# Normalised rows of pairs 2 and 3, and the root of pair 5, moved to ScalarE in a one-core decoder layer

## Chip, cores and metric

One core of one Trainium2 chip runs one program. The metric is the device time of one launch in microseconds (us), the median over several launches. TensorE does matrix products, VectorE and ScalarE work on 128 partitions at a time, GpSimd is a slower general engine that here also issues the indirect transfers, SyncE issues the other transfers. In the rows they are PE (PEld: its weight loads), DVE, ACT, POOL and SP.

## What is computed

A pre-norm decoder layer on 2,048 tokens of 128 features (32 sequences of 64), in three stages, each added to its input:

```python
x = x + attn(layernorm(x))                    # 16 heads, rotary positions, softmax
x = x + xattn(layernorm(x), ctx, ctx)         # 8 heads; decay matrix from gates, per-head norm
x = x + ffn(layernorm(x))                     # 8 experts, each token goes to the one with the largest logit

def layernorm(x): return (x - mean(x)) / sqrt(var(x) + 1e-5)

# ffn, for xn = layernorm(x):
top1 = argmax(xn @ gate_W + gate_b)
for e in range(8):
    mask = (top1 == e)
    h = gelu((xn * mask) @ W1[e] + b1[e])
    out = out + (h @ W2[e] + b2[e]) * mask
```

## The kernel before

The program for each engine is written out by hand, with semaphores between the engines; every engine takes its instructions strictly in order. The tokens are 16 tiles of 128 rows, in four groups of four tiles; two tiles are a pair (pairs 0 to 7, two to a group).

Self-attention comes first, then cross-attention pair by pair, then routing and the experts. In the cross-attention a pair p goes through stations that are spread over the following pairs' turns. In the turn of pair p, TensorE makes scores and decay logarithms, ScalarE their exponentials (`weights`), VectorE the product (`weigh`) and the keys of tiles further on (`decay_keys`, tile `d_lhs`); TensorE makes the heads of pair p-1, ScalarE their absolute normalisers and squares (`heads`), VectorE the variances (`scales`, tiles `x_n`, `h_sum`, `h_var`). GpSimd takes the root of `h_var` as a power of -0.5 (`root`, tile `h_scale`). In the turn of pair p also, VectorE applies the scales to the heads of pair p-2 (`group_norm`), GpSimd multiplies by the norm's weights and adds the residual (`add_heads`, L512 and L517), which gives the rows that enter the experts' stage (`x2`, the upper half of `srow`); VectorE takes their mean and variance (`z_stats`), GpSimd the root (`z_rstd`).

What follows differs by pair. Rows of pairs 0 to 3 are normalised by VectorE in the turn three pairs later (`z_normalise` of VectorE, L1193), turned by TensorE four pairs later (`turn_zn`), copied by ScalarE (`normed`), and multiplied by the gate's weights (`logits`). Rows of pairs 4 to 7 are turned unnormalised (`turn_rows`); the logits are multiplied by the root afterwards, and ScalarE normalises the rows as scale times row plus shift (`z_normalise` of ScalarE, L856), with the scale in `z_late` and the shift, -mean times scale, made by VectorE (`z_shift`, L1201, tile `z_move`). GpSimd takes the roots of pairs 4 and 5 into `z_late`; those of pairs 6 and 7 come from ScalarE's square root (tile `z_root`) and a reciprocal on VectorE.

When a group's logits are there, VectorE finds the expert of each token and a running count (`route`, L1207 to L1234), TensorE sums counts over tokens (`ranks`), VectorE makes the positions (`place`, tile `dest`), and GpSimd scatters the four tiles of the group into rows sorted by expert in HBM, one indirect transfer a tile (`scatter`, L531). A scatter waits for `dest`, for the rows and for the normalised rows of its group. SyncE reads sorted rows back once groups 0 to 2 are scattered; the experts' stage then runs over 23 tiles of sorted rows on TensorE, ScalarE and VectorE.

In the turn of pair 7 ScalarE loads the table of the square root (L824) and takes the root of `h_var` of pair 5 itself; behind the loop stand the rest of pairs 6 and 7, the shifts, the routing of groups 2 and 3, and the table of GELU (L870).

In the profile's rows `rot` also stands for the group norm's result and its product (`h_norm`, `h_out`), `q_part` for the squares of the heads, `xn_t` for the turned rows, `prob` and `prob_t` for the decay and its products, since these share memory.

Of the kernel before, what the change touches and what calls it, by code (L numbers as in the profile page):

```python
# [23 lines left out]
ACT = mybir.ActivationFunctionType  # L24
X = mybir.AxisListType.X

B, S, D = 32, 64, 128
P = 128
# [15 lines left out]
PAIRS = TILES // 2  # L44
# [73 lines left out]
def there(index):  # L118

    return not isinstance(index, int) or index >= 0  # L120
# [23 lines left out]
def build(nc, x, ctx_in, wq, bq, wk, bk, wv, bv, ig_w, ig_b, fg_w, fg_b, norm_w, gate_w, gate_b,  # L144
# [8 lines left out]
    with ctx:  # L153
        def sb(name, shape, dt=F32):
            return ctx.enter_context(nc.sbuf_tensor(name, shape, dt))
# [38 lines left out]
        srow = sb("srow", [P, TILES, ROW])  # L194
# [66 lines left out]
        z_var = sb("z_var", [P, 2, 2])  # L261
# [1 line left out]
        last_var = sb("last_var", [P, 2, 2])  # L263
        z_root = sb("z_root", [P, 2, 2])
        z_rstd = sb("z_rstd", [P, 2, 2])
        z_move = sb("z_move", [P, 4, 2])
        z_late = sb("z_late", [P, 4, 2])
        logit = sb("logit", [P, G, E])
        l_max = sb("l_max", [P, G])
        l_eq = sb("l_eq", [P, G, E])  # L270
# [155 lines left out]
        def _(pool):  # L426
# [108 lines left out]
            def pair(p, pp, last=False):  # L535

                if last:
                    scatter(0, (0, 1))
                if there(p - 2):
                    add_heads(p - 2, pp, p - 1, p - 1)  # L540
                if there(p - 1) and p < PAIRS - 2:
                    pool.wait_ge(h_var_ready, p)
                    root(h_scale[:, 1 - pp], h_var[:, 1 - pp], PH).then_inc(h_scale_ready, 1)
                if last:
                    scatter(0, (2, 3))
                    scatter(1, (0,))
                    add_heads(PAIRS - 1, 1, PAIRS, PAIRS - 1)
                if there(p - 2):
                    pool.wait_ge(z_var_ready, p - 1)
                    to = z_rstd[:, pp] if p < PAIRS - 2 else z_late[:, pp]  # L550
                    root(to, z_var[:, pp], 2).then_inc(z_rstd_ready, 1)


# [92 lines left out]
        def _(act):  # L646
# [150 lines left out]
            def normed(p, pp):  # L797
# [2 lines left out]
                act.wait_ge(zn_turned, p + 1)  # L800
                copy(zn_t[:, pp], zt_b[:, 256 * pp:256 * pp + 256]).then_inc(zn_t_ready, 1)

            def pair(g, pp, gates_of=None):
                p = 2 * g + pp
                for k in range(2):
                    t = 2 * pp + k
                    weights(g * G + t, t)
                    if gates_of is not None:
                        step = g * G + t
                        if step == 0:  # L810
                            ctx_copy(gates_of, source=zt_b)
                            a_copy(gates_of - 1)
                        if step == 1:
                            floor(gates_of - 1)
                        if step == 2:
                            yn_copy(gates_of, source=zt_b)
                        if step == 4:
                            soft_plus(gates_of)
                        if step == 6:
                            a_copy(gates_of)  # L820
                        if step == 7:
                            floor(gates_of)
                    if k == 1 and p == PAIRS - 1:
                        act.preload_act_table(ACT.Sqrt)  # L824
                        act.wait_ge(h_var_ready, p - 1)
                        nc.scalar.activation(h_root[:, 1], h_var[:, 1], ACT.Sqrt).then_inc(h_root_ready, 1)
                    if k == 1 and there(p - 1):
                        heads(p - 1, 1 - pp)
                    if k == 0 and there(p - 4):
                        normed(p - 4, pp)  # L830
                    if g + 1 < GROUPS and t < 3:
                        for part in (2 * t, 2 * t + 1):
                            operands(g + 1, part)

            soft_plus(GROUPS - 2)
            for g in range(2):
# [8 lines left out]
            def turned_rows(p):  # L845

                act.wait_ge(zn_turned, p + 1)
                pp = p % 2
                copy(zn_t[:, pp], last_zt_b if p == PAIRS - 1 else zt_b[:, 256 * pp:256 * pp + 256]).then_inc(zn_t_ready, 1)

            def z_normalise(p):

                act.wait_ge(z_move_ready, p - 3)
                for k in range(2):
                    row = srow[:, 2 * p + k]
                    nc.scalar.activation(row[:, 0:D], row[:, D:2 * D], ACT.Identity, bias=z_move[:, p - 4, k:k + 1],  # L856
                                         scale=z_late[:, p - 4, k:k + 1]).then_inc(zn_ready, 1)

            heads(q, 1)
            turned_rows(p - 2)  # L860
            for n in range(2):
# [3 lines left out]
            z_normalise(p - 2)  # L865
            turned_rows(p)
            turned_rows(q)
            act.wait_ge(z_var_ready, PAIRS)
            nc.scalar.activation(z_root[:], last_var[:], ACT.Sqrt).then_inc(z_root_ready, 1)
            act.preload_act_table(ACT.Gelu)  # L870
# [46 lines left out]
        def _(dve):  # L917
# [271 lines left out]
            def z_normalise(p, pp):  # L1189
                dve.wait_ge(z_rstd_ready, p + 1)  # L1190
                for k in range(2):
                    to = srow[:, bass.ds(2 * p + k, 1), 0:D].rearrange("p o d -> p (o d)")
                    V.tensor_scalar(to, x2(p, k), z_mv[:, pp, k, 0:1], z_rstd[:, pp, k:k + 1], ALU.subtract,  # L1193
                                    ALU.mult).then_inc(zn_ready, 1)

            def z_shift(a, b):

                dve.wait_ge(z_rstd_ready, b)
                a, n = a - 4, b - a
                mean = (z_mv if n == 1 else last_mv)[:, a % 2:a % 2 + n, :, 0]  # L1200
                V.scalar_tensor_tensor(z_move[:, a:a + n], mean, -1.0, z_late[:, a:a + n], ALU.mult, ALU.mult).then_inc(z_move_ready, n)  # L1201

            def route(g, source=logit_b):
# [3 lines left out]
                raw = source[:, 0:G * E].rearrange("p (t e) -> p t e", t=G)  # L1207
                if g >= 2:
                    dve.wait_ge(z_rstd_ready, 2 * g + 2)
                    rstd = z_late[:, 2 * g - 4:2 * g - 2].rearrange("p a t -> p (a t)")  # L1210
                    k = vl.add(V.tensor_tensor(logit[:], raw, rstd.unsqueeze(2).to_broadcast([P, G, E]), ALU.mult))
                    dve.wait_ge(vec_l, 6 * g + max(g - 2, 0) + k)
                    raw = logit[:]
# [48 lines left out]
            def pair(g, pp, gates_of=None, last=False):  # L1262
# [22 lines left out]
                if p == PAIRS - 1:  # L1285
                    dve.wait_ge(h_root_ready, 1)
                    V.reciprocal(h_scale[:, 1], h_root[:, 1]).then_inc(h_scale_ready, 1)
                if there(p - 2):
                    group_norm(p - 2, pp)
                if there(p - 3) and p < PAIRS - 1:  # L1290
                    z_normalise(p - 3, 1 - pp)
                if p == PAIRS - 1:
                    z_shift(p - 3, p - 2)
# [48 lines left out]
                n = vz.add(V.bn_aggr(last_mv[:, k // 2, k % 2], z_stat[:, k // 2, k % 2]))  # L1342
            vz.wait(dve, p, n)
            V.tensor_scalar(last_var[:], last_mv[:, :, :, 1], LN_EPS, None, ALU.add).then_inc(z_var_ready, 2)
            z_shift(p - 1, p)
            route(2)
            dve.wait_ge(z_root_ready, 1)
            V.reciprocal(z_late[:, 2:4], z_root[:]).then_inc(z_rstd_ready, 2)
            place(2)
            z_shift(p, p + 2)  # L1350
            route(3, source=last_logit_b)
# [506 lines left out]
```

## Time and profile before

| | |
|---|---|
| Median of 3 runs | 254.62 us (254.56 to 256.9) |
| The profiled execution | 255.75 us, span 253.9 us |
| TensorE busy | 215.9 us (85%) |
| VectorE busy | 181.1 us (71%) |
| GpSimd busy | 152.1 us (60%) |
| ScalarE busy | 134.0 us (53%) |
| Chain that ended last | PE 49%, DVE 25%, issue 11%, DMA 5%, ACT 4%, POOL 3% |

Busy shares are averages over the whole span. The cross-attention's pairs run up to about 176 us, the end of routing to about 200 us, the experts from there. In a row of the timeline the number in brackets is the idle time of the engine just ahead of the instruction, with the engine, tile and line that ended it where the profile names one.

### The profile page before, as it was taken

Reading aid. Unit: us, or ns where it says so; the run is one execution under the profiler, and the core shown is the slowest. Engines: PE = TensorE matmul, PEld = TensorE weight load, DVE = VectorE, ACT = ScalarE, POOL = GpSimd, SP = SyncE. Lnnn points to the kernel's source line nnn. Section 1 sums busy time; section 2 is a strip of 40 time slices with the busy share of each in tenths; the row PEclk is TensorE's granted clock in tenths of the full one; section 3 lists DMA queues with packets and bytes.
Section 4 is the critical chain, followed back from the end, with each engine's and each line's share of the span. In section 5 each row is a group of like instructions: output and inputs, shape, how many; then the busy total and the mean of one; then the engine's idle time right before and its main releaser. Section 6 shows DMA issues by size and latency. Waiting matters only on the chain.

```text
span 253.9 us, 6510 instructions
## 1 busy us (share of the span) xinstructions
PE 215.9 (85%) x1999; PEld 175.3 (69%) x1999; DVE 181.1 (71%) x537; ACT 134.0 (53%) x310; POOL 152.1 (60%) x163
## 2 busy tenths in 40 slices
PE   0876879899999999996999898967549599999991
PEld 0435558767887788785778687756444399999980
DVE  2768999989899898969665897998988433333320
ACT  2202375954445444864475756324362288888850
POOL 3248959325942695257324679847777347777763
PEclk9999999999999999999799999999658999999997
DMA  6699999979926993799200000003122633333100
GB/s 196 157 178 338 295 269 221 199 198 230 222 69 174 232 224 78 211 222 227 47 3 3 1 4 0 0 0 128 62 86 105 145 107 96 92 104 93 46 17 0
DMA packets 33712, 32.23 MB, mean 127 GB/s; under 512 B 6479, under 2 KB 30598, under 8 KB 33684
## 3 DMA queue, kind: packets, MB, share of 16 engines
q1 hardware_dynamic: 32180, 28.73, 48.8%
q0 software_dynamic: 1504, 3.16, 3.6%
q8 instruction: 14, 0.23, 0.4%
q14 instruction: 14, 0.11, 0.2%
HBM read 11.88 MB, written 20.46 MB: 127 GB/s over the span
## 4 chain that ended last, share of the span: by engine, by line
PE 49%; DVE 25%; issue 11%; DMA 5%; ACT 4%; POOL 3%; SPq 1%; POOLq 1%; ACTq 0%; DVEq 0%
PE bank L1442 42%; PE bank L1502 3%; DVE smax L1005 3%; DMA xall<-in_x 2%; DVE prob L1009 2%; DVE d_lhs L1259 2%; DMA sorted_rows<-srow,dest 2%; PE bank L1798 2%; DVE srow L954 1%; DVE srow L1193 1%; DMA yn_t_all<-sorted_rows 1%; POOL rot L443 1%; PE bank L1537 1%; ACT d_rhs L647 1%; DVE xn L972 1%
## 5 line engine op out<-in xcount | busy, mean ns | idle before, releaser
L1442 PE MATMUL bank<-k_slot,q_part 128*128 128x256 f32 x128 | 34.6, 394 | 3.4 <-DVE k_slot L1131 2.7
L656 ACT ACTIVATE prob<-prob 128x512 f32<-128x512 f32 x32 | 20.2, 630 | 32.2 <-DVE prob L1009 31.9
L630 POOL DMA_INDIRECT out<-v_blk,tile_token x23 | 22.8, 990 | 16.0 <-issue 11.2
L1427 DVE TENSOR_TENSOR v_blk<-bank,yn_t_all 128x128 f32<-128x128 f32 x23 | 6.7, 292 | 31.8 <-PE bank L1442 31.8
L882 ACT ACTIVATE prob<-bank,b_t 128x128 f32<-128x128 f32 x92 | 26.1, 365 | 6.3 <-PE bank L1442 6.2
L1005 DVE TENSOR_REDUCE smax<-bank 128x8 f32<-128x512 f32 x32 | 24.8, 774 | 2.6 <-PE bank L1442 2.5
L1442 PEld LDWEIGHTS bank<-k_slot,q_part 128*128 128x128 f32 x128 | 21.8, 189 | 6.4 <-issue 4.2
L1442 PEld LDWEIGHTS bank<-v_blk,prob_t 128*64 128x64 f32 x512 | 21.7, 137 | 6.2 <-issue 4.4
L1442 PE MATMUL bank<-w_sb,prob 128*128 x184 | 25.0, 279 | 1.1 <-ACT prob L882 1.1
L647 ACT ACTIVATE prob_t<-bank 128x512 f32<-128x512 f32 x32 | 17.5, 594 | 12.8 <-PE bank L1502 12.7
L1442 PE MATMUL bank<-v_blk,prob_t 128*64 128x18 f32 x512 | 23.3, 213 | 1.0 <-ACT prob_t L647 1.0
L1442 PEld LDWEIGHTS bank<-w_sb,prob 128*128 128x128 f32 x184 | 22.3, 192 | 1.6 <-issue 1.4
L1009 DVE TENSOR_TENSOR prob<-bank,smax 128x512 f32<-128x512 f32 x32 | 22.1, 692 | 1.7
L1502 PE MATMUL bank<-cst,prob 128*128 128x128 f32 x128 | 17.7, 275 | 2.3 <-ACT prob L656 2.3
L531 POOL DMA_INDIRECT sorted_rows<-srow,dest x16 | 15.9, 996 | 5.9 <-issue 4.9
L1442 PE MATMUL bank<-xn_t,w_t 128*128 128x512 f32 x32 | 18.1, 701 | 1.4 <-ACT xn_t L647 1.4
L1502 PEld LDWEIGHTS bank<-cst,prob 128*128 128x128 f32 x128 | 14.8, 141 | 5.0 <-ACT prob L656 3.5
L437 POOL TENSOR_TENSOR x_rstd<-x_var,cst 128x4 f32<-128x4 f32 x4 | 4.1, 1021 | 22.4 <-DVE x_var L1042 22.4
L786 ACT ACTIVATE prob<-bank 128x512 f32<-128x512 f32 x16 | 9.5, 595 | 15.1 <-PE bank L1442 15.0
L437 POOL TENSOR_TENSOR h_scale<-h_var,cst 128x16 f32<-128x16 f32 x5 | 14.5, 2905 | 4.8 <-DVE h_var L1163 4.8
L1442 PE MATMUL bank<-d_rhs,d_lhs 128*128 128x256 f32 x64 | 17.3, 395 | 0.0
L452 POOL TENSOR_TENSOR q_part<-rot,cst 128x512 f32<-128x512 f32 x15 | 15.4, 1041 | 1.4 <-DVE k_slot L1131 0.9
(213 smaller groups left out, 511.7 us busy)
## 6 DMA issues: line engine op xcount, KB each, us to landing
sorted_rows<-zeros SPq DMA_DIRECT2D x8, 2056.0 KB, 20.5
yn_t_all<-sorted_rows SPq DMA_DIRECT2D x23, 128.5 KB, 2.1
w_sb<-in_L_ffn_W SPq DMA_DIRECT2D x1, 2048.0 KB, 10.1
ctx_tok<-in_ctx SPq DMA_DIRECT2D x4, 256.0 KB, 3.0
ctx_v<-in_ctx SPq DMA_DIRECT2D x2, 512.0 KB, 8.8
xall<-in_x SPq DMA_DIRECT2D x1, 768.0 KB, 5.4
cst<-constants SPq DMA_DIRECT2D x1, 581.0 KB, 4.4
ctx_t_all<-in_L_ffn_b SPq DMA_DIRECT2D x1, 512.0 KB
```

The lines of the kernel that those rows point to most:

```text
L437: return nc.gpsimd.tensor_tensor(to, var, const("minus_half").to_broadcast([P, n]), ALU.pow)
L452: nc.gpsimd.tensor_tensor(q_part[:, 2 * t:2 * t + 2], q.unsqueeze(2).to_broadcast([P, 2, 4, S]), const("quarter").unsqueeze(1).unsqueeze(3 ...
L531: pool.indirect_dma_start(sorted_rows, bass.IndirectOffsetOnAxis(ap=dest[:, t:t + 1], axis=0), srow[:, t], None, bounds_check=E * REGION - ...
L630: pool.indirect_dma_start(out_rows, bass.IndirectOffsetOnAxis(ap=tile_token[:, s:s + 1], axis=0), f_out[:, s, :], None, bounds_check=TOK - ...
L647: copy = lambda o, i: nc.scalar.activation(o, i, ACT.Copy)
L656: nc.scalar.activation(prob[:, i % 4], prob[:, i % 4], ACT.Exp, scale=HD ** -0.5).then_inc(exped, 1)
L786: nc.scalar.activation(decay[:, t % 2], dl_b[t % 2][:], ACT.Exp).then_inc(decay_ready, 1)
L882: o = nc.scalar.activation(f_hid[:, s, f], bank[s % 2][:, f], ACT.Gelu, bias=b1_t[:, bass.ds(e * FC + c, 1)])
L1005: V.tensor_reduce(smax[:, u], src, X, ALU.max).then_inc(vec_p, 1)
L1009: V.tensor_tensor(prob[:, i % 4].rearrange("p (a k) -> p a k", k=S), src, smax[:, u].unsqueeze(2).to_broadcast([P, 8, S]), ALU.subtract).t ...
L1442: mm = lambda o, a, b, start=True, stop=True: T.matmul(o, a, b, start=start, stop=stop, skip_group_check=True)
L1502: o = T.transpose(tp[u % 2][:, c * P:(c + 1) * P], prob[:, u % 4, c * P:(c + 1) * P], ident)
```

## The change

VectorE no longer normalises the rows of pairs 2 and 3. In the turns of pairs 5 and 6 it makes their shift instead, ahead of the group norm, and ScalarE normalises the rows at the end of its part of the turn, by the function that it has for pairs 4 to 7. The roots of pairs 2 and 3, still GpSimd's, go into `z_late`, which has room for six pairs instead of four.

GpSimd no longer takes the root of pair 5, in the turn of pair 7. ScalarE takes its square root behind the copies of the last turned rows (tile `z_root_one`), and VectorE a reciprocal behind the variance of the last two pairs, ahead of the shift of pair 5.

```diff
@@ GpSimd, pair
-                if there(p - 2):
+                if there(p - 2) and not last:
                     pool.wait_ge(z_var_ready, p - 1)
-                    to = z_rstd[:, pp] if p < PAIRS - 2 else z_late[:, pp]
+                    to = z_rstd[:, pp] if p < 4 else z_late[:, p - 4]
                     root(to, z_var[:, pp], 2).then_inc(z_rstd_ready, 1)
@@ ScalarE
+            def z_normalise(p):
+
+                act.wait_ge(z_move_ready, p - 1)
+                for k in range(2):
+                    row = srow[:, 2 * p + k]
+                    nc.scalar.activation(row[:, 0:D], row[:, D:2 * D], ACT.Identity, bias=z_move[:, p - 2, k:k + 1],
+                                         scale=z_late[:, p - 2, k:k + 1]).then_inc(zn_ready, 1)
...
+                if p in (5, 6):
+                    z_normalise(p - 3)
...
             turned_rows(p)
             turned_rows(q)
+            act.wait_ge(z_var_ready, p)
+            nc.scalar.activation(z_root_one[:], z_var[:, 1], ACT.Sqrt).then_inc(z_root_ready, 1)
             act.wait_ge(z_var_ready, PAIRS)
             nc.scalar.activation(z_root[:], last_var[:], ACT.Sqrt).then_inc(z_root_ready, 1)
@@ VectorE
             def z_shift(a, b):
                 dve.wait_ge(z_rstd_ready, b)
-                a, n = a - 4, b - a
+                a, n = a - 2, b - a
...
+                if p in (5, 6):
+                    z_shift(p - 3, p - 2)
                 if there(p - 2):
                     group_norm(p - 2, pp)
-                if there(p - 3) and p < PAIRS - 1:
+                if there(p - 3) and p < 5:
                     z_normalise(p - 3, 1 - pp)
...
             V.tensor_scalar(last_var[:], last_mv[:, :, :, 1], LN_EPS, None, ALU.add).then_inc(z_var_ready, 2)
+            dve.wait_ge(z_root_ready, 1)
+            V.reciprocal(z_late[:, 3], z_root_one[:]).then_inc(z_rstd_ready, 1)
             z_shift(p - 1, p)
             route(2)
-            dve.wait_ge(z_root_ready, 1)
-            V.reciprocal(z_late[:, 2:4], z_root[:]).then_inc(z_rstd_ready, 2)
+            dve.wait_ge(z_root_ready, 2)
+            V.reciprocal(z_late[:, 4:6], z_root[:]).then_inc(z_rstd_ready, 2)
```

VectorE's order in the turn of pair 5, from the last keys to the statistics of pair 3's rows, before and then after (the line numbers differ by the lines that were put in; 1168 became 1173, 1155 became 1160):

```order
L1259 TENSOR_TENSOR d_lhs<-a_gate_t,cst 32x2x128
L1168 TENSOR_TENSOR rot<-bank,h_scale 128x256
L1193 TENSOR_SCALAR srow<-srow,z_mv,z_rstd 128x128 x2
L1155 SCALAR_TENSOR_TENSOR x_n<-x_abs,m_eps 128x16
L1158 TENSOR_REDUCE h_sum<-q_part 128x16
L1160 SCALAR_TENSOR_TENSOR x_n<-x_n 128x16
L1163 TENSOR_TENSOR h_var<-h_sum,x_n 128x16
L1180 BN_STATS z_stat<-srow 128x6 x2
```

```order
L1264 TENSOR_TENSOR d_lhs<-a_gate_t,cst 32x2x128
L1206 SCALAR_TENSOR_TENSOR z_move<-z_mv,z_late 128x2
L1173 TENSOR_TENSOR rot<-bank,h_scale 128x256
L1160 SCALAR_TENSOR_TENSOR x_n<-x_abs,m_eps 128x16
L1163 TENSOR_REDUCE h_sum<-q_part 128x16
L1165 SCALAR_TENSOR_TENSOR x_n<-x_n 128x16
L1168 TENSOR_TENSOR h_var<-h_sum,x_n 128x16
L1185 BN_STATS z_stat<-srow 128x6 x2
```

The two row normalisations behind the group norm (`rot<-bank,h_scale`) are gone, and a small shift stands ahead of it; the turn of pair 6 changes in the same way.

ScalarE's order from the heads of pair 4 to the table load in the turn of pair 7, before and then after (`prob<-bank` are the decay weights, `xn_t<-bank` the turned rows):

```order
L794 ACTIVATE x_abs<-bank 128x16
L795 ACTIVATE q_part<-bank 128x256
L786 ACTIVATE prob<-bank 128x512
L647 ACTIVATE xn_t<-bank 128x256
L786 ACTIVATE prob<-bank 128x512
L794 ACTIVATE x_abs<-bank 128x16
L795 ACTIVATE q_part<-bank 128x256
L786 ACTIVATE prob<-bank 128x512
L647 ACTIVATE xn_t<-bank 128x256
L786 ACTIVATE prob<-bank 128x512
L824 ACT_TABLE_LOAD
```

```order
L796 ACTIVATE q_part<-bank 128x256
L809 ACTIVATE srow<-srow,z_move,z_late 128x128 x2
L787 ACTIVATE prob<-bank 128x512
L648 ACTIVATE xn_t<-bank 128x256
L787 ACTIVATE prob<-bank 128x512
L795 ACTIVATE x_abs<-bank 128x16
L796 ACTIVATE q_part<-bank 128x256
L809 ACTIVATE srow<-srow,z_move,z_late 128x128 x2
L787 ACTIVATE prob<-bank 128x512
L648 ACTIVATE xn_t<-bank 128x256
L787 ACTIVATE prob<-bank 128x512
L833 ACT_TABLE_LOAD
```

Two rows now stand ahead of the weights of tile 12 and two ahead of those of tile 14.

## Rows read from the trace of the kernel before

**Rows 1.** Windows by stage: engines' busy us (x count), PE clock, DMA share, GB/s.
```profile
157.50:165.10 7.60, 7.03 (x84) 5.81 (x84) 6.97 (x26) 2.27 (x8) 6.45 (x5) 1.00 0.00 0
200.20:253.90 53.70, 47.01 (x390) 45.28 (x390) 15.63 (x67) 36.43 (x111) 33.19 (x46) 0.97 0.25 71
```

**Rows 2.** Chain of waits ahead of the experts: start us, us, what.
```profile
192.17 3.88 DMA sorted_rows<-srow,dest
```

**Rows 3.** Timeline of GpSimd at the tail: start us, us, instruction [idle before, releaser].
```profile
183.10 0.73 POOL L437 TENSOR_TENSOR z_late<-z_var,cst 128x2 f32<-128x2 f32 x1 [0.47 <-DVE z_var L1187]
...
188.34 0.97 POOL L531 DMA_INDIRECT sorted_rows<-srow,dest  x1 [0.69 <-ACT srow L856]
189.60 0.98 POOL L531 DMA_INDIRECT sorted_rows<-srow,dest  x1 [0.30 <-issue]
```

**Rows 4.** Timeline of VectorE at the tail: shift of pair 5, routing of group 2.
```profile
184.40 0.15 DVE L1201 SCALAR_TENSOR_TENSOR z_move<-z_mv,z_late 128x2 f32<-128x2 f32 x1
184.47 0.18 DVE L1211 TENSOR_TENSOR logit<-bank,z_late 128x32 f32<-128x32 f32 x1
...
186.51 0.17 DVE L1348 RECIPROCAL z_late<-z_root 128x4 f32<-128x4 f32 x1
...
187.32 0.16 DVE L1244 TENSOR_TENSOR dest<-rank_of,region 128x4 int32<-128x4 f32 x1
```

**Rows 5.** Timeline of VectorE in the turn of pair 5.
```profile
159.44 0.42 DVE L1259 TENSOR_TENSOR d_lhs<-a_gate_t,cst 32x256 f32<-32x256 f32 x1
159.89 0.42 DVE L1168 TENSOR_TENSOR rot<-bank,h_scale 128x256 f32<-128x256 f32 x1
...
162.42 0.49 DVE L1180 BATCH_NORM_STATS2 z_stat<-srow 128x6 f32<-128x128 f32 x2
```

**Rows 6.** Timeline of GpSimd in the turn of pair 5.
```profile
159.22 0.69 POOL L437 TENSOR_TENSOR z_rstd<-z_var,cst 128x2 f32<-128x2 f32 x1
160.49 0.73 POOL L512 TENSOR_TENSOR rot<-rot,nw 128x256 f32<-128x256 f32 x1 [0.57 <-DVE rot L1168]
161.40 0.72 POOL L517 TENSOR_TENSOR srow<-xall,rot 128x256 f32<-128x256 f32 x1 [0.18 <-POOL rot L512]
```

**Rows 7.** Timeline of VectorE in the turn of pair 6.
```profile
167.49 0.42 DVE L1168 TENSOR_TENSOR rot<-bank,h_scale 128x256 f32<-128x256 f32 x1
167.83 1.07 DVE L1193 TENSOR_SCALAR srow<-srow,z_mv,z_rstd 128x128 f32<-128x128 f32 x2
...
170.02 0.49 DVE L1180 BATCH_NORM_STATS2 z_stat<-srow 128x6 f32<-128x128 f32 x2
```

**Rows 8.** Timeline of ScalarE in the turn of pair 7 and the tail.
```profile
171.16 0.60 ACT L786 ACTIVATE prob<-bank 128x512 f32<-128x512 f32 x1 [1.34 <-PE bank L1442]
171.77 1.28 ACT L824 ACT_TABLE_LOAD   x1
...
179.03 0.87 ACT L856 ACTIVATE srow<-srow,z_move,z_late 128x128 f32<-128x128 f32 x2
...
184.53 0.20 ACT L869 ACTIVATE z_root<-last_var 128x4 f32<-128x4 f32 x1 [0.73 <-DVE last_var L1344]
```

**Rows 9.** Timeline of TensorE in the turn of pair 7.
```profile
168.95 0.44 PE L1673 MATMUL bank<-cst,srow 128*128 128x128 f32 x2 [0.55 <-DVE srow L1193]
```

**Rows 10.** Timeline of VectorE: routing of group 0, then the turn of pair 7.
```profile
164.94 0.14 DVE L1230 TENSOR_SCALAR region<-l_idx 128x4 f32<-128x4 f32 x1
...
171.55 1.29 DVE L1147 TENSOR_TENSOR prob_t<-bank,prob 128x512 f32<-128x512 f32 x2
173.31 0.25 DVE L1287 RECIPROCAL h_scale<-h_root 128x16 f32<-128x16 f32 x1 [0.47 <-ACT h_root L826]
...
176.20 0.66 DVE L1230 TENSOR_SCALAR region<-l_idx 128x4 f32<-128x4 f32 x1
...
176.88 0.17 DVE L1155 SCALAR_TENSOR_TENSOR x_n<-x_abs,m_eps 128x16 f32<-128x16 f32 x1
```

**Rows 11.** Timeline of GpSimd in the turn of pair 7.
```profile
176.10 0.73 POOL L517 TENSOR_TENSOR srow<-xall,rot 128x256 f32<-128x256 f32 x1 [0.18 <-POOL rot L512]
```

More of the change, by code:

```diff
@@ L265, in build @@
         z_rstd = sb("z_rstd", [P, 2, 2])
-        z_move = sb("z_move", [P, 4, 2])
-        z_late = sb("z_late", [P, 4, 2])
+        z_move = sb("z_move", [P, 6, 2])
+        z_late = sb("z_late", [P, 6, 2])
+        z_root_one = sb("z_root_one", [P, 2])
         logit = sb("logit", [P, G, E])
@@ L849, in turned_rows @@
                 copy(zn_t[:, pp], last_zt_b if p == PAIRS - 1 else zt_b[:, 256 * pp:256 * pp + 256]).then_inc(zn_t_ready, 1)
[L851 to L857, printed above, removed]
             heads(q, 1)
@@ L1209, in route @@
                     dve.wait_ge(z_rstd_ready, 2 * g + 2)
-                    rstd = z_late[:, 2 * g - 4:2 * g - 2].rearrange("p a t -> p (a t)")
+                    rstd = z_late[:, 2 * g - 2:2 * g].rearrange("p a t -> p (a t)")
                     k = vl.add(V.tensor_tensor(logit[:], raw, rstd.unsqueeze(2).to_broadcast([P, G, E]), ALU.mult))
```

## The prediction

> **What bounds the kernel now.** I read the windows by stage first. After 200.2 us TensorE is busy for 47.0 of 53.7 us and its work there is not touched [rows 1]; so a change ahead of it is worth what it moves the start of that stage. Next the chain of waits: the last stage starts when the rows of the first 12 tiles have been scattered, and the last of those issues stands at 192.17, with 3.88 us to its landing [rows 2]. The four issues of group 2 begin at 188.34 and follow each other, so the end moves with 188.34. The row there has 0.69 us idle ahead of it [rows 3]; the positions of group 2 (`dest`) are done at 187.32 + 0.16 = 187.48 [rows 4], 0.86 us earlier. I take that as the wait that ends last. So the question is how much earlier VectorE comes to `dest` of group 2.
>
> Between 157.5 and 165.1 VectorE is busy for 6.97 of 7.60 us [rows 1], and it looks like the bound. But see what it waits for. In pair 5 the group norm ends at 159.89 + 0.42 = 160.31, GpSimd multiplies from 160.49, adds from 161.40 to 162.12, and only then can the statistics of these rows start; they start at 162.42 [rows 5, 6]. So VectorE reaches the statistics only 0.30 us after GpSimd is through: the row normalisation of the pair before, which stands between the two, lies almost wholly inside the time in which VectorE would wait for GpSimd.
>
> **The change, part by part.** *Two normalisations leave VectorE* (pairs 2 and 3, two rows each, at 160.23 and 167.83, both 1.07 us a pair; the second stands in [rows 7]). A shift `z_move` comes in for each, ahead of the group norm: 0.15 us, with the next operation 0.07 us behind it [rows 4].
>
> Pair 5: the keys end at 159.44 + 0.42 = 159.86 [rows 5], but the shift needs the root of pair 2, which GpSimd ends at 159.22 + 0.69 = 159.91 [rows 6]. Behind the waiting shift stand the group norm, and behind that GpSimd's multiplication. The hand-over lies between nothing and the 0.18 us of the group norm to GpSimd; I take 0.10. The shift starts at 160.01, the group norm at 160.08 and ends at 160.50. From its end to the statistics it takes 162.12 - 160.31 = 1.81 and a hand-over of 0.18, which is 1.99. The statistics start at 162.49 where they now start at 162.42: +0.07 (-0.03 to +0.15). The 1.07 us that left VectorE have become a wait for GpSimd's sum. Routing group 0 stands behind, and moves as much.
>
> Pair 6: the group norm at 167.49 [rows 7] comes 0.07 later by that, and 0.07 later by the second shift, whose root has long been there: 167.63, end 168.05, statistics at 170.04 in place of 170.02: +0.02 (-0.08 to +0.10).
>
> *ScalarE gets the rows.* Two rows took 0.87 us [rows 8]. For pair 3: shift at 167.56, done 167.71, hand-over 0.05 (as from the normalised row, 167.83 + 1.07 = 168.90, to TensorE at 168.95 [rows 7, 9]), rows done at 168.63, TensorE's turn at 168.68: 0.27 us before the 168.95 of now (0.19 to 0.37). Behind that turn stand the scores of tile 15, ScalarE's weights of tile 15 (171.16), the table load (171.77, 1.28 us) and the root for which VectorE waits 0.47 us at 173.31 [rows 8, 9, 10]. So this wait shrinks to 0.20, and VectorE goes on 0.27 us earlier. The rows also stand ahead of the weights of tiles 12 and 14 in ScalarE's queue. Tile 14's then end at about 168.63 + 0.60 = 169.23, and VectorE uses them from 171.55 [rows 10]: cover of 2.3 us, cost nothing; without it 0.87 us a pair.
>
> *Routing of group 1.* Here VectorE meets GpSimd. `region` takes 0.66 us from 176.20 and ends at 176.86, where the same operation took 0.14 in group 0; GpSimd's addition runs from 176.10 to 176.83 [rows 10, 11]. So a VectorE operation is held until GpSimd's is nearly over. GpSimd's place hangs on the positions of group 0, thus on pair 6 (+0.02), not on the 0.27. The next VectorE operation, `x_n` at 176.88, reads two tiles of SBUF; freed 0.14 before 176.86, it starts at 176.72 + 0.02, that is 0.14 earlier. Bounds: 0.27 earlier where nothing holds it, no gain where it is held to the addition's very end. I take 0.14, since the row shows the hold.
>
> The Trainium skill ("SBUF — State Buffer", section "Who interferes with whom") says that VectorE with two SBUF inputs, or in a two-port mode, and a GpSimd operation that reads SBUF exclude each other, whoever comes first, for the whole instruction. The `region` row agrees in that it ends with the addition. By this rule part of the 1.07 us was waiting too, which `x_n2` would do instead; by the rows alone it is work that leaves; the sum is the same by both, as the statistics wait for GpSimd.
>
> *Root of pair 5.* GpSimd loses 0.73 us and a wait of 0.47 at 183.10 [rows 3]. It comes to group 2 some 1.2 us earlier and waits there for `dest`: worth nothing while `dest` comes last; at most the 0.39 by which 0.69 exceeds the usual 0.30 between issues (189.60 [rows 3]). ScalarE's new root fits into the 0.73 us that it idles ahead of 184.53 [rows 8]. VectorE gets a reciprocal ahead of the shift at 184.40, and the shift and the logits wait for it: 0.17 us [rows 4] and a hand-over of 0.03, +0.20 (0.17 to 0.30). This lies on the path, with no cover.
>
> **Sum.** -0.14 carried to the tail (the +0.02 of pair 6 is in it), +0.20 there: +0.06 us. The profiled execution took 255.75 us (span 253.9); it would take 255.8. The median of the runs is 254.62; the same difference gives 254.7.
>
> **The rivals.** *The lock is dodged (faster).* 0.27 us earlier, the last operations of the routing get through before GpSimd's addition takes the port; then the stall of 0.66 - 0.14 = 0.52 us falls away too: -0.27 - 0.52 + 0.20 = -0.59, 254.0; with the 0.39 on GpSimd's side 253.6. For: the order of arrival seems to decide. Against: an operation that goes first holds GpSimd up, and `x_n` then meets the addition. In a sentence beside it: by the skill's page named above, whoever issues first has the port, which is what would make this so.
>
> *The lock bites harder (slower).* Place: the same routing. If two of VectorE's operations of about 0.16 us (the size of `dest` [rows 4]) get in ahead of GpSimd's multiplication and addition, these end 0.32 later, and `x_n` follows: -0.14 + 0.32 + 0.20 = +0.38, 255.0. With a third one (0.16) and the upper bounds of the shifts (+0.08) and of the reciprocal (+0.10) it is +0.72, 255.3. It is slower than before as soon as the addition ends more than 0.14 us later than now. Against: GpSimd came first in the rows.
>
> *VectorE is the bound all the way.* Then 2 x (1.07 - 0.07) - 0.20 = 1.8 us are gained, 252.8. Its busy share speaks for it; the statistics that need GpSimd's sum speak against.
>
> *It only moves work*: nothing on the path changes but the reciprocal, 254.8; this lies within the likeliest.
>
> **How the numbers follow.** Likeliest (254.4 to 254.9): 0.57, with the last rival in it. Dodged: 0.20. Harder: 0.18. VectorE bound: 0.05. The range 253.7 to 255.3 leaves out the last case and the ends of the two before it. About 1% (2.5 us) is what a measurement of this kernel can tell from no change; only the VectorE case comes near it, so faster 0.03, within 0.95, slower 0.02.
>
> **What would show it.** In the profile after: statistics of pairs 5 and 6 idle behind GpSimd's addition by 0.7 us or more, at about 162.5 and 170.0; TensorE's turn of pair 3 near 168.7 and the reciprocal of `h_scale` near 173.0; `x_n` near 176.7; `dest` of group 2 near 187.5; GpSimd's first issue of group 2 waiting over 1 us, at 188.4. The prediction is wrong if the statistics follow the sums on VectorE with no wait, if the scatter of group 2 moves without `dest`, or if the last stage itself changes length.

## The result, and the profile after

The changed kernel takes 254.2 us in the median of 20 runs (252.2 to 255.77), the kernel before 256.29 in 20 runs beside them (254.1 to 259.67): ratio 0.9926, 95% interval 0.9904 to 0.9947. That is 1.9 us less (1.4 to 2.5), where +0.06 was forecast. The profiled execution took 254.7 us with a span of 252.6, against 255.75 and 253.9: 1.3 us of span are gone. Some executions are slow (over 1.5% above the fastest of their kernel): ratios here and below leave them out, medians and ranges do not, and the trace of the copy of the changed kernel (below) is of one, so no reading rests on it alone.

The page of the changed kernel, busy time and the chain that ended last by engine; both are nearly those of before:

```profile
PE 215.4 (85%) x1999; PEld 175.0 (69%) x1999; DVE 179.5 (71%) x536; ACT 135.5 (54%) x315; POOL 151.4 (60%) x162
...
PE 48%; DVE 23%; issue 10%; POOL 6%; DMA 5%; ACT 4%; SPq 1%; POOLq 1%; ACTq 0%; DVEq 0%
```

The windows that answer to [rows 1], same columns:

```profile
157.50:165.10 7.60, 7.02 (x84) 5.80 (x83) 6.17 (x25) 3.34 (x10) 6.71 (x6) 1.00 0.00 0
...
198.80:252.60 53.80, 47.09 (x390) 45.36 (x390) 15.99 (x69) 36.31 (x111) 33.18 (x46) 0.98 0.26 74
```

The last stage starts earlier and has kept its length. Between 157.5 and 165.1 VectorE has 0.80 us less to do (6.17 for 6.97) and ScalarE 1.07 more; the stage does not end sooner by that. VectorE's timeline after the change, in answer to [rows 4, 5, 7, 10], shows why:

```profile
162.40 0.49 DVE L1185 BATCH_NORM_STATS2 z_stat<-srow 128x6 f32<-128x128 f32 x2 [0.74 <-POOL srow L518]
...
169.93 0.49 DVE L1185 BATCH_NORM_STATS2 z_stat<-srow 128x6 f32<-128x128 f32 x2 [0.75 <-POOL srow L518]
...
172.96 0.25 DVE L1292 RECIPROCAL h_scale<-h_root 128x16 f32<-128x16 f32 x1 [0.20 <-ACT h_root L835]
...
176.13 0.65 DVE L1160 SCALAR_TENSOR_TENSOR x_n<-x_abs,m_eps 128x16 f32<-128x16 f32 x1
...
184.14 0.16 DVE L1353 RECIPROCAL z_late<-z_root_one 128x2 f32<-128x2 f32 x1
184.34 0.16 DVE L1206 SCALAR_TENSOR_TENSOR z_move<-z_mv,z_late 128x2 f32<-128x2 f32 x1
...
187.20 0.16 DVE L1249 TENSOR_TENSOR dest<-rank_of,region 128x4 int32<-128x4 f32 x1
```

The time that left VectorE has become a wait for GpSimd's sum ahead of both statistics (0.74 and 0.75 us), which start at 162.40 and 169.93 where they started at 162.42 and 170.02 [rows 5, 7]. At the tail `dest` of group 2 ends at 187.36, 0.12 us earlier than before [rows 4]. GpSimd's timeline, last three scatters of group 1 and all four of group 2, in answer to [rows 3]:

```profile
182.57 1.02 POOL L532 DMA_INDIRECT sorted_rows<-srow,dest  x1 [0.19 <-issue]
183.89 0.97 POOL L532 DMA_INDIRECT sorted_rows<-srow,dest  x1 [0.30 <-issue]
185.16 0.97 POOL L532 DMA_INDIRECT sorted_rows<-srow,dest  x1 [0.30 <-issue]
188.21 0.98 POOL L532 DMA_INDIRECT sorted_rows<-srow,dest  x1 [2.08 <-ACT srow L809]
189.50 0.97 POOL L532 DMA_INDIRECT sorted_rows<-srow,dest  x1 [0.31 <-issue]
190.78 0.97 POOL L532 DMA_INDIRECT sorted_rows<-srow,dest  x1 [0.30 <-issue]
192.05 0.98 POOL L532 DMA_INDIRECT sorted_rows<-srow,dest  x1 [0.30 <-issue]
```

Group 2 is issued 0.12 us earlier than before (192.05 for 192.17), as `dest` is. Only group 1's three come much earlier, by about 1.5 us; the last of them stood before at

```profile
186.67 0.97 POOL L531 DMA_INDIRECT sorted_rows<-srow,dest  x1 [0.30 <-issue]
```

So the other 1.2 us must lie behind the last issue. The chain of waits, after:

```profile
192.05 3.23 DMA sorted_rows<-srow,dest
...
196.00 2.82 DMA yn_t_all<-sorted_rows
```

and the second of these lines before (the first is [rows 2]):

```profile
196.76 3.44 DMA yn_t_all<-sorted_rows
```

The first products of the experts, before and then after:

```profile
200.41 1.06 PE L1442 MATMUL bank<-q_part,rot_a 128*128 128x128 f32 x8
```

```profile
199.11 1.16 PE L1451 MATMUL bank<-q_part,rot_a 128*128 128x128 f32 x8
```

The last scatter lands in 3.23 us instead of 3.88 (-0.65), and the read of the sorted rows that waits for it takes 2.82 instead of 3.44 (-0.62). With -0.12 for the issue, +0.01 from the landing to the read's start and +0.08 from its end to the experts' first product the sum is -1.30, the whole difference of the spans.

### The profile page after: what moved, and what is told of

Same layout as the page of the kernel before. It is cut to its first block, busy times and chain, and to the rows that moved or that the text cites. A ratio compares the mean times of both kernels' runs of the same rounds, so it can differ in the third digit from the quotient of the medians.

```text
span 252.6 us, 6513 instructions
## 1 busy us (share of the span) xinstructions
PE 215.4 (85%) x1999; PEld 175.0 (69%) x1999; DVE 179.5 (71%) x536; ACT 135.5 (54%) x315; POOL 151.4 (60%) x162
## 4 chain that ended last, share of the span: by engine, by line
PE 48%; DVE 23%; issue 10%; POOL 6%; DMA 5%; ACT 4%; SPq 1%; POOLq 1%; ACTq 0%; DVEq 0%
PE bank L1451 42%; PE bank L1511 3%; DVE smax L1010 3%; DMA xall<-in_x 2%; DVE prob L1014 2%; POOL h_scale L438 2%; PE bank L1807 2%; DVE srow L959 1%; DMA sorted_rows<-srow,dest 1%; DVE d_lhs L1264 1%; POOL rot L444 1%; PE bank L1546 1%; DMA yn_t_all<-sorted_rows 1%; ACT d_rhs L648 1%; DVE xn L977 1%
## 5 line engine op out<-in xcount | busy, mean ns | idle before, releaser
L462 POOL TENSOR_TENSOR k_slot<-rot,cst 128x512 f32<-128x512 f32 x15 | 15.4, 1041 | 0.5 <-POOL rot L444 0.5
```

What stands on the lines that cost most here:

```text
L462: nc.gpsimd.tensor_tensor(k_slot[:, :, c], rot[:, 1, c].unsqueeze(1).to_broadcast([P, 4, P]), const("slot").unsqueeze(2).to_broadcast([P, ...
```

## The experiments

What is read from every trace is the **distance** from GpSimd's first scatter to the experts' first product (before 200.41 - 172.68 = 27.73 us, after 199.11 - 172.59 = 26.52), since the work ahead starts up to 4 us earlier in one run than in another, and the landings of group 2's scatters. The first scatter of all stands, before and then after, at

```profile
172.68 1.21 POOL L531 DMA_INDIRECT sorted_rows<-srow,dest  x1 [0.79 <-issue]
```

```profile
172.59 1.21 POOL L532 DMA_INDIRECT sorted_rows<-srow,dest  x1 [0.79 <-issue]
```

The medians are told too, but a plain copy of the kernel before gave 0.9971, so a single ratio decides little.

**Which part of the change does it.** The root alone, into the kernel before:

```diff
@@ GpSimd, pair
-                if there(p - 2):
+                if there(p - 2) and not last:
@@ ScalarE, behind the copies of the last turned rows
+            act.wait_ge(z_var_ready, p)
+            nc.scalar.activation(z_root_one[:], z_var[:, 1], ACT.Sqrt).then_inc(z_root_ready, 1)
@@ VectorE, behind last_var
+            dve.wait_ge(z_root_ready, 1)
+            V.reciprocal(z_late[:, 1], z_root_one[:]).then_inc(z_rstd_ready, 1)
...
```

> The kernel before with only the root of pair 5 moved (ScalarE's root, VectorE's reciprocal, no root on GpSimd in the turn of pair 7); VectorE still normalises pairs 2 and 3. Theory A (backlog: group 1's last three scatters leave earlier, the transfer queue is empty when group 2 starts, its rows land sooner): group 1's last scatter is issued about 185.4 instead of 186.67, the last scatter of group 2 lands in about 3.2 us instead of 3.88, the experts start about 0.5 to 1 us earlier although dest of group 2 comes 0.2 us later; time 0.5 to 2 us below the kernel before. Theory B (the gain comes from the normalisations leaving VectorE): 0.2 us slower than before, landing still 3.9. Theory C (landing times differ by chance from one execution to the next): no difference from before beyond the reciprocal, landing anywhere between 3 and 4.

and the rows alone, the changed kernel with the root left to GpSimd:

```diff
-                if there(p - 2) and not last:
+                if there(p - 2):
@@ ScalarE and VectorE
-            act.wait_ge(z_var_ready, p)
-            nc.scalar.activation(z_root_one[:], z_var[:, 1], ACT.Sqrt).then_inc(z_root_ready, 1)
...
-            V.reciprocal(z_late[:, 3], z_root_one[:]).then_inc(z_rstd_ready, 1)
...
```

> The change without its root of pair 5: ScalarE normalises pairs 2 and 3, GpSimd still takes the root of pair 5 ahead of group 1's last three scatters. Theory A: dest of group 2 comes 0.3 us earlier, group 1's last scatter about 186.4, landing of group 2's last scatter still 3.8 to 4.0; time 0.2 to 0.4 us below before. Theory B: almost the whole gain, 1.5 to 2.4 us below before. Theory C: 0.3 below before.

The root alone has the distance 26.76 and a last landing of 2.9 us, the rows alone 27.65 and 3.8: in the traces the root does it. The medians are 254.91 and 255.5 beside 255.77, ratios 0.9999 (0.9968 to 1.003) and 1.0024 (0.9985 to 1.0063); the first does not show the microsecond that its trace shows, and 0.5 to 2 us had been expected of it. In that trace TensorE's idle products (the loop of `mm` on `bank[2]`, whose result nobody uses) ended last, not the rows:

```profile
189.89 8.76 PE bank L1447 x14
```

They end at 198.65, the first product follows at 199.21; so part of what the earlier landing gives is not used there. The same 14 take 7.69 us in the trace of the changed kernel, and 9.22 in that of its copy (below), where they also end last.

**Is it GpSimd's place or its work?** Two kernels put a power of the same size back into the changed kernel, on a tile that nobody reads: one where the root stood, ahead of group 1's last three scatters, one behind them.

```diff
@@ e3: GpSimd, pair
+                if last:
+                    pool.wait_ge(z_var_ready, p - 1)
+                    root(spare[:, 0], z_var[:, pp], 2)
@@ e4: GpSimd, behind the loop
             scatter(1, (1, 2, 3))
+            pool.wait_ge(z_var_ready, PAIRS - 2)
+            root(spare[:, 0], z_var[:, 1], 2)
```

> The change, with the power that GpSimd lost put back at its old place, ahead of group 1's last three scatters, waiting for the same variance, but writing a spare tile that nobody reads. VectorE's and ScalarE's work is that of the change. Theory A: the gain goes: group 1's last scatter at 186.4 to 186.5, landing of group 2's last scatter 3.8 to 4.0, time within 0.3 us of the kernel before. Theories B and C: as the change, 1.3 to 2.4 us below before.

> The same added power as in the run with it ahead, but behind group 1's last three scatters, in the 2.08 us in which GpSimd waits for dest of group 2. Theory A: as the change: landing of group 2's last scatter 3.1 to 3.4, time as the change, 1.3 to 2.4 us below before; GpSimd's extra work itself costs nothing here. If GpSimd's work as such were what costs time (its port, its sequencer), this run would lose as much as the one with the power ahead.

GpSimd's timeline with the power ahead:

```profile
181.32 0.73 POOL L439 TENSOR_TENSOR spare<-z_var,cst 128x2 f32<-128x2 f32 x1 [0.47 <-DVE z_var L1196]
...
184.91 0.97 POOL L533 DMA_INDIRECT sorted_rows<-srow,dest  x1 [0.30 <-issue]
186.69 0.97 POOL L533 DMA_INDIRECT sorted_rows<-srow,dest  x1 [0.80 <-ACT srow L813]
```

and with it behind:

```profile
184.63 0.98 POOL L533 DMA_INDIRECT sorted_rows<-srow,dest  x1 [0.30 <-issue]
185.62 0.76 POOL L439 TENSOR_TENSOR spare<-z_var,cst 128x2 f32<-128x2 f32 x1
187.71 1.04 POOL L533 DMA_INDIRECT sorted_rows<-srow,dest  x1 [1.33 <-ACT srow L812]
```

Ahead, the gap between the two groups' issues is 1.78 us and the distance 27.60, as before the change; behind, it is 3.08 and 26.24, although GpSimd does the same work. So by the traces it is not GpSimd's 0.73 us that count, but how early group 1's scatters are issued. The medians do not tell the two kernels apart: 255.02 and 254.81, ratios 0.9969 (0.9934 to 1.0004) and 0.9974 (0.994 to 1.0008), where 1.3 to 2.4 us below the kernel before had been expected of the second.

**The backlog of scatters.** If early scatters help only because group 2 then finds no backlog of earlier ones, the kernel before must get short landings too when group 2 is held back. Two powers on a spare tile do that:

```diff
             scatter(1, (1, 2, 3))
+            pool.wait_ge(z_var_ready, PAIRS - 2)
+            root(spare[:, 0], z_var[:, 1], 2)
+            root(spare[:, 1], z_var[:, 1], 2)
...
```

> The kernel before with two powers of GpSimd more (on a spare tile) between the scatters of group 1 and those of group 2, which holds group 2's four issues back by 0.7 to 1.1 us. Theory A (transfers are worked off in order at about 1.1 us each, so that group 2 queues behind group 1): the hold is paid back by shorter landings: 3.6 to 3.9 us for the first and 3.0 to 3.3 for the last in place of 4.5 and 3.9; the last rows land within 0.3 us of where they landed without the hold, and the distance from the first scatter to the first products stays within 0.4 of 27.7. Theory C, and any in which landing does not depend on what was issued before: landing as in the kernel before, distance 28.4 to 28.8, time 0.7 to 1.1 us slower.

Beside it ran plain copies of both kernels:

> The kernel before once more, unchanged, for a second trace. Theory A (backlog): the landings around group 2 repeat: 4.5 to 5.0 us for group 1's last scatter, 4.4 to 4.8 for the first of group 2, 3.8 to 4.1 for its last; the experts' first products start 27.5 to 27.9 us after the first scatter's issue (27.73 in the first trace). Theory C (chance): landing of the last one anywhere between 2.8 and 4.1, and the distance between 26.2 and 27.8. Time: same as before.

> The change once more, unchanged. Theory A: landing of group 2's four scatters 2.8 to 3.4 us, first products 26.2 to 26.8 us after the first scatter's issue (26.52 in the first trace); time 1 to 2.4 us below before. Theory C: landing anywhere between 2.8 and 4.1, and the distance between 26.2 and 27.8.

GpSimd's timeline with group 2 held back, and then the chain of that kernel:

```profile
186.29 0.97 POOL L532 DMA_INDIRECT sorted_rows<-srow,dest  x1 [0.30 <-issue]
187.27 1.41 POOL L438 TENSOR_TENSOR spare<-z_var,cst 128x2 f32<-128x2 f32 x2
188.86 1.04 POOL L532 DMA_INDIRECT sorted_rows<-srow,dest  x1 [0.18 <-issue]
```

```profile
192.75 3.25 DMA sorted_rows<-srow,dest
196.70 2.93 DMA yn_t_all<-sorted_rows
```

Counted from the first scatter, the last issue comes 192.75 - 172.32 = 20.43 us later, against 191.91 - 172.45 = 19.46 in the copy of before: held back by 0.97. The distance is no longer for it, 27.54 against 27.97: the landing (3.2 us for 3.8) and the read (2.93 for 3.71) give the hold back. Ratio 0.9999 (0.9965 to 1.0034), the copy of before 0.9971 (0.9938 to 1.0004), that of after 0.9898 (0.9861 to 0.9935).

The view of one line's instructions gives the landings of group 2's four issues. Before:

```profile
DMA to landing us min/median/max: 3.9/4.2/4.5
```

After:

```profile
DMA to landing us min/median/max: 3.1/3.2/3.4
```

All kernels of this document together (the gap is from the issue of group 1's last scatter to that of group 2's first; landings from the view of DMA issues, one issue at a time):

| kernel | gap us | landing of group 1's last | of group 2's first | of group 2's last | distance us |
|---|---|---|---|---|---|
| before | 1.67 | 4.8 | 4.5 | 3.9 | 27.73 |
| copy of before | 1.66 | 4.9 | 4.6 | 3.8 | 27.97 |
| rows alone | 1.66 | 5.0 | 4.8 | 3.8 | 27.65 |
| power ahead | 1.78 | 5.0 | 4.4 | 4.1 | 27.60 |
| before, group 2 held | 2.57 | 4.4 | 3.3 | 3.2 | 27.54 |
| after | 3.05 | 4.1 | 3.1 | 3.2 | 26.52 |
| copy of after | 3.06 | 4.5 | 3.1 | 3.0 | 26.94 |
| root alone | 3.07 | 4.4 | 3.0 | 2.9 | 26.76 |
| power behind | 3.08 | 4.3 | 3.0 | 2.8 | 26.24 |
| reciprocal early (below) | 2.93 | 4.1 | 3.0 | 2.7 | 25.97 |
| before, 8 idle products (below) | 1.65 | 5.5 | 5.2 | 4.8 | 28.51 |
| before, 6 idle products (below) | 1.65 | 5.0 | 5.1 | 4.4 | 28.29 |
| after, 8 idle products (below) | 3.06 | 4.8 | 3.5 | 3.6 | 27.34 |
| after, 6 idle products (below) | 3.07 | 4.6 | 3.6 | 3.3 | 26.58 |

Gaps up to 1.78 give a first landing of 4.4 to 5.2, gaps from 2.57 on 3.0 to 3.6, whichever kernel it is. The last four rows come from a chip of their own, with somewhat longer landings. In the kernel before group 1's last scatter, issued at 186.67, lands at 191.47, and group 2's at 192.84, 193.90, 194.99 and 196.05 (issue plus landing): about 1.1 us apart although they are issued 1.28 apart. That is what a backlog looks like that shortens by only 0.2 us a scatter: four scatters do not clear it, a pause of some 2.5 us does. The scatters of groups 0 to 2 count up one semaphore, so the landings come in the order of issue by the way they are counted; only the last, for which the read waits, is surely the scatter's own.

Where the time goes is another question. The windows behind the last issue of group 2 (columns as in [rows 1]), before (issue at 192.17) and then after (192.05):

```profile
193.70:194.25 0.55, 0.55 (x3) 0.31 (x2) 0.48 (x5) 0.12 (x1) 0.55 (x1) 1.00 0.67 239
194.25:194.98 0.73, 0.73 (x3) 0.25 (x3) 0.66 (x4) 0.68 (x2) 0.42 (x2) 1.00 0.00 0
```

```profile
193.58:194.13 0.55, 0.55 (x3) 0.25 (x2) 0.48 (x5) 0.12 (x1) 0.55 (x1) 1.00 0.67 239
194.13:194.86 0.73, 0.73 (x3) 0.31 (x2) 0.66 (x4) 0.68 (x2) 0.42 (x2) 1.00 0.00 0
```

In both kernels the packets that the profile records for this scatter move some 1.5 us after its issue and are through by 194.25 and 194.13. They are not held back. The landing follows 1.80 us later before (196.05) and 1.15 us after (195.28): the 0.65 us lie between the recorded packets and the landing, and what happens there no run shows. The Trainium skill ("DMA: Bandwidth & Descriptors", section "Two DMAs through the same engine are not ordered") says that descriptors in one queue of a transfer engine start in order but are pipelined, with reading and writing in separate queues. No run here shows the two sides apart.

**TensorE's clock.** The copy of before shows something that the one trace of before does not. TensorE, first products of the experts, and the windows (columns as in [rows 1]):

```profile
199.22 0.30 PE L1798 MATMUL bank<-cst,yn_t_all 128*128 128x128 f32 x1 [1.58 <-DMA yn_t_all<-sorted_rows]
...
200.42 1.92 PE L1442 MATMUL bank<-q_part,rot_a 128*128 128x128 f32 x8
```

```profile
199.00:201.00 2.00, 1.15 (x5) 0.99 (x6) 0.80 (x4) 0.00 (x0) 0.58 (x2) 0.74 0.89 222
201.00:203.00 2.00, 2.00 (x12) 2.00 (x11) 0.55 (x3) 0.45 (x2) 0.73 (x2) 0.50 0.18 47
```

The clock falls to 0.50 (1.2 of 2.4 GHz) after TensorE has waited 1.58 us for the rows and then 0.64 more; the first eight products take 1.92 us. In the trace of before they take 1.06 at a clock of 1.00 after waits of 1.48 and 0.79. From the first product to the end of the span it is 254.8 - 200.42 = 54.4 us here and 253.9 - 200.41 = 53.5 there, 0.9 us less. To see whether the wait does it, one idle product more (or fewer: 6), in either kernel:

```diff
-            for _ in range(7):
+            for _ in range(8):
```

> The kernel before with eight instead of seven idle products (512 columns each, result unused) that TensorE runs ahead of the experts. Theory K (a second part of the gain: where TensorE waits long for the rows after these products, as the kernel before does, its granted clock can fall to the lower level at the start of the experts, as in its second trace, and cost over 1 us): the added product takes 0.85 to 1.1 us out of that wait, no stretch from 199 to 205 us has a clock of 0.5; time 0.3 to 1 us below before. Theory A alone: nothing is gained, since the rows come no sooner: within 0.3 us of before.

> The kernel before with six instead of seven idle products ahead of the experts, so TensorE waits about 1 us longer for the rows. Theory K: the clock falls at the start of the experts in most executions, the first products there take 0.35 to 0.4 us each instead of 0.28, time 0.5 to 1.5 us above before. Theory A alone: no change, within 0.3 us of before.

> The change with eight instead of seven idle products ahead of the experts. In the change's two traces TensorE waited 1.1 us for the rows in one and not at all in the other, where the idle products ended last. If the products now bind, they take back 0.3 to 1 us: first products 27.0 to 27.8 us after the first scatter's issue in place of 26.5 to 26.9, time 0.3 to 1 us above the change, 0.5 to 1.5 below before. If the rows always come last: as the change.

> The change with six instead of seven idle products. Where the idle products ended last, 0.3 to 0.6 us are won (first products 26.2 to 26.6 us after the first scatter's issue); under theory K the wait for the rows, 2 us where it was 1.1, brings the fall of the clock back in some executions, which costs over 1 us in these. Time within 0.5 us of the change, 1 to 2.4 below before.

The kernel before with 6 idle products, TensorE and the windows:

```profile
197.54 1.04 PE L1798 MATMUL bank<-cst,yn_t_all 128*128 128x128 f32 x2 [3.10 <-DMA yn_t_all<-sorted_rows]
198.43 2.08 PE L1442 MATMUL bank<-q_part,rot_a 128*128 128x128 f32 x8
```

```profile
197.00:199.00 2.00, 1.33 (x4) 0.93 (x5) 0.85 (x4) 0.00 (x0) 0.45 (x1) 0.64 0.99 243
199.00:201.00 2.00, 2.00 (x12) 2.00 (x11) 0.34 (x3) 0.28 (x2) 0.86 (x2) 0.51 0.36 57
```

and with 8:

```profile
199.56 0.58 PE L1798 MATMUL bank<-cst,yn_t_all 128*128 128x128 f32 x2 [0.44 <-DMA yn_t_all<-sorted_rows]
200.31 1.16 PE L1442 MATMUL bank<-q_part,rot_a 128*128 128x128 f32 x8 [0.17 <-DVE q_part L1409]
```

| idle products | before: median, ratio | after: median, ratio |
|---|---|---|
| 6 | 258.67, 1.003 (0.9999 to 1.0061) | 255.63, 0.9881 (0.9814 to 0.9948) |
| 7 | 257.62 | not run on this chip |
| 8 | 256.68, 0.9972 (0.9944 to 1.0) | 255.63, 0.9901 (0.9864 to 0.9938) |

With 6 the wait is 3.10 us and the clock falls to 0.51; with 8 it is 0.44 and the clock stays at 1.00. From the first product to the end it is 54.8 and 53.7 us. (The idle products take 7.09 us with 6, 7.76 with 7 in the trace of before and 10.11 with 8, so these waits differ by more than one product.) The kernel before gains 2.0 us in the median from 6 to 8, 1.5 by the ratios. The ratios of the kernel after with 6 and 8 lie within each other's intervals, and no fall shows in its four traces. The mean clock of each execution fits this: in the kernel before it is 0.938 or lower in 7 of 12 executions with 6 products, in 10 of 25 with 7 and in none of 12 with 8, and in none of the 14 of the kernel after. But it is a mean over the whole execution, 0.944 in the trace with 6, so it does not show where the clock fell.

With 8 in both kernels 1.05 us are left between the medians (256.68 to 255.63), 1.8 between the ratios, and 28.51 - 27.34 = 1.17 between the distances. With 6 in both, where the traces show the fall in the kernel before only, it is 3.04 and 3.8, and 1.71 between the distances. An estimate of the clock's share of the gain is what the eighth product takes out of the kernel before, 257.62 - 256.68 = 0.94 by the medians and 0.7 by the ratio; since the interval of that ratio reaches 1.0, it is indicated, not shown. The execution in which the clock fell with 6 products was the fastest of its 12 (256.1), as its work ahead was early.

**A shorter tail still.** The reciprocal that the change put on the path, made earlier:

```diff
@@ ScalarE
             turned_rows(p)
-            turned_rows(q)
             act.wait_ge(z_var_ready, p)
             nc.scalar.activation(z_root_one[:], z_var[:, 1], ACT.Sqrt).then_inc(z_root_ready, 1)
+            turned_rows(q)
@@ VectorE: ahead of the last variance instead of behind it
+            dve.wait_ge(z_root_ready, 1)
+            V.reciprocal(z_late[:, 3], z_root_one[:]).then_inc(z_rstd_ready, 1)
             vz.wait(dve, p, n)
@@ VectorE, turn of pair 5: the shift stands behind the group norm
...
```

> The change with its two costs on VectorE taken off: ScalarE takes pair 5's root ahead of the last copy and VectorE its reciprocal ahead of the aggregation of the last two pairs, and in the turn of pair 5 the shift stands behind the group norm. Theory A: dest of group 2 comes 0.15 to 0.35 us earlier relative to the first scatter's issue than in the change (14.77 us there), landings 2.8 to 3.4, first products 26.0 to 26.5 us after the first scatter's issue; time 0.1 to 0.4 us below the change, too little for the runs to tell.

The distance is 25.97, the shortest of all; the median is 253.94 and the ratio 0.9963 (0.9931 to 0.9994), with the copy of after at 254.38 and 0.9898 beside it. The two measures disagree, so it is not shown to beat the changed kernel.

## Why the prediction was wrong

*Two normalisations leave VectorE*: held. Statistics of pairs 5 and 6 were put at 162.49 and 170.04 and start at 162.40 and 169.93, idle 0.74 and 0.75 us behind GpSimd. The rival in which VectorE is the bound all the way falls with that.

*ScalarE gets the rows*: held. TensorE's turn was put at 168.68, the wait for the root at 0.20 with VectorE going on at 173.04:

```profile
168.60 0.44 PE L1682 MATMUL bank<-cst,srow 128*128 128x128 f32 x2 [0.21 <-ACT srow L809]
```

It starts at 168.60, the wait is 0.20 and the reciprocal starts at 172.96.

*Routing of group 1*: the mechanism held, the size was off. `x_n` was to start 0.14 us earlier, at 176.74. It starts at 176.13 and takes 0.65 us where it took 0.17 [rows 10]: it ends at 176.78, 0.27 earlier than 177.05. GpSimd's addition holds it:

```profile
176.02 0.72 POOL L518 TENSOR_TENSOR srow<-xall,rot 128x256 f32<-128x256 f32 x1 [0.18 <-POOL rot L513]
```

This ends at 176.74. The Trainium skill ("SBUF — State Buffer", section "Who interferes with whom") says that VectorE with two SBUF inputs is kept out for the whole of a GpSimd instruction that reads SBUF; the row agrees to 0.04 us. So the routing ahead dodged the addition and the next operation met it, as the prediction had said against its rival of the dodged lock.

*The reciprocal, +0.20*: held, 184.14 to 184.34. `dest` of group 2 came out at -0.12 instead of +0.06, as `x_n` gave 0.27 and not 0.14 and the routing of group 2 gave 0.05 more. From the end of `dest` to the first issue it is 0.85 us, 0.86 before.

*Root of pair 5* is the step that failed: "It comes to group 2 some 1.2 us earlier and waits there for `dest`: worth nothing while `dest` comes last; at most the 0.39". The first half held: GpSimd waits 2.08 us, its first issue stands at 188.21. "Worth nothing" did not. The three scatters that are issued 1.5 us earlier leave a gap of 3.05 us ahead of group 2 where 1.67 stood, and with such a gap landings are shorter. The 3.88 us to the last landing, which the sum took as fixed ("the end moves with 188.34"), held 0.65 us of a backlog. Nothing in the working asked how the 3.88 came about; the view of DMA issues had the hint, as the landings before fall from 4.8 for group 1's last to 3.9 for group 2's last. The term is -0.65 us for the landing and -0.62 for the read behind it, where 0 stood. The experiments show in traces that the gap makes the landing short, from both sides: the power ahead closes it in the changed kernel, the held group opens it in the kernel before. That the read is faster because less is in flight beside it was not tried by itself, and 0.62 is at the large end: the read takes 2.96 to 3.71 us in the six traces with the small gap and 2.82 to 3.07 in the eight with the large one.

Of the signs that the prediction named all but the start of `x_n` came out near their places, and none of them was a landing: the step that failed had no sign. The time of 254.2 us lies inside the written range of 253.7 to 255.3 by luck: the range was counted from the 254.62 of three runs, and beside 256.29 it is about 255.4 to 257.0. One working in the rivals is wrong as well: with the lock biting harder the kernel is not slower only when the addition ends 0.14 us later, since the prediction's own sum is +0.06 without that.

How the median gain of 1.9 us (1.4 to 2.5) is made up stays open in part. The traces give 1.3 us; the rest may be the clock that some executions of before lose. That fall is shown in the traces of two kernels, its share of the median only indicated. No kernel with a part of the change alone shows the gain in its ratio, nor does the one with the power behind, which has all of the change.

## What to carry to other kernels

A transfer's time to landing is not a constant of the transfer: list it for the successive issues of one engine, and if it falls or rises along the list, work taken from the issuing engine ahead of an earlier group may be worth something even where the later group waits for other data. An issuer that waits idle at the end is no proof that its earlier work was free. Where an engine is kept busy with idle products until data come, a shorter wait can give back more than its length, and a profile of one execution need not show that.

## What the runs showed of the hardware

- The four scatters of group 2 (128 rows each, issued by GpSimd 1.28 us apart) land 2.7 to 3.9 us after their issue in the eight traces with a gap of 2.57 us or more ahead of them, and 3.8 to 5.3 in the six with a gap of 1.78 or less; in these they land 1.0 to 1.2 us apart on average. In the traces of before and after the recorded packets of the last one move some 1.5 us after its issue, whether it lands late or early. Group 1's landings grow even after a pause (3.3, 4.5, 4.1 after the change), group 2's do not (3.1, 3.4, 3.2, 3.2); why is open.
- The granted clock fell to 0.50 after TensorE had waited 1.58 + 0.64 us between the idle products and the experts, and to 0.51 after 3.10 us; it stayed at 1.00 in another execution with nearly the same waits (1.48 + 0.79 in the trace of before).
- VectorE's `x_n`, with two SBUF inputs, took 0.65 us where it took 0.17, and ended 0.04 us after GpSimd's addition.
